# Another order of the seven down-projection products, weight operands prepared one head later, and a shorter opening lag

### What does this kernel compute?

```python
x = layernorm(x + attention(x, wq, wk, wv, wo))     # 16 heads of 128, rotary embedding on half of each head
gate = silu(((wq_gate - 128) * s_gate) @ x)         # integer weights, 5632 hidden units
up   =      ((wq_up   - 128) * s_up  ) @ x
x = layernorm(x + ((wq_down - 128) * s_down) @ (gate * up))
```

### What does the change do?

Four things change together. The down products run in the order M7, M5, M4, M3, M1, M2, M6 instead of M7, M5, M4, M2, M3, M1, M6; the operands in `HS`, the table `W_OF`, the destinations of the evictions and the residual loads follow it, so that the rows of the first half of each token half (`c_row(1, ...)`) are complete after passes 8 and 9 instead of 10 and 11. In the last pass, the reciprocal and the normalization of a row (`last_row`) are put on VectorE's queue after the first tile of the next row. The down weights are loaded, shifted and combined in heads 2 to 12 instead of 1 to 11, so that the first two loads start in head 2 instead of in head 0. In the opening, the second pair stays 4 slices behind in the first half and 2 in the second half, and all of its first half is issued before the second half begins.

```diff
--- before.py
+++ after.py
@@ -28,8 +28,8 @@
 NWU = 22
 NWS = 12
 NAS = 6
-PRODUCTS = ("M7", "M5", "M4", "M2", "M3", "M1", "M6")
-W_OF = (4, 6, 0, 5, 1, 2, 3)
+PRODUCTS = ("M7", "M5", "M4", "M3", "M1", "M2", "M6")
+W_OF = (4, 6, 0, 1, 2, 5, 3)
 C_SHIFT = 24.0
 ASCL = 1.0 / math.sqrt(HD)
 EPS = 1e-5
@@ -524,9 +524,6 @@
             g.wait_ge(pe_pro, 12)
             wv_load(1)
             wk_load(2)
-            g.wait_ge(pe_job, 2)
-            wp_load(0)
-            wp_load(1)
             for h in range(1, NH - 1):
                 if h >= 2:
                     g.wait_ge(pe_job, JOB_OF["K", h - 1, 3] + 1 if h >= 3 else 1)
@@ -536,16 +533,16 @@
                 else:
                     g.wait_ge(pe_job, JOB_OF["Q", h - 1, 3] + 1)
                 wq_load(h + 1)
+                if 3 <= h <= 13:
+                    wp_store(2 * (h - 3))
                 if 2 <= h <= 12:
-                    wp_store(2 * (h - 2))
-                if 2 <= h <= 11:
-                    wp_load(2 * (h - 1))
+                    wp_load(2 * (h - 2))
                 g.wait_ge(pe_job, JOB_OF["V", h, 3] + 1)
                 wv_load(h + 1)
+                if 3 <= h <= 13:
+                    wp_store(2 * (h - 3) + 1)
                 if 2 <= h <= 12:
-                    wp_store(2 * (h - 2) + 1)
-                if 2 <= h <= 11:
-                    wp_load(2 * (h - 1) + 1)
+                    wp_load(2 * (h - 2) + 1)
                 if h == 13:
                     g.wait_ge(wps_st, 16 * NWU)
                     for i in range(2):
@@ -603,12 +600,12 @@
             for i in range(3):
                 g.wait_ge(x1f_st[i], x1_stored(NT, i))
             g.wait_ge(dve_hs, 10 * NQ)
-            xc_load(0, 0, 2, 1)
-            xc_load(8, 1, 2, 1)
-            xc_load(16, 0, 1, 2)
-            xc_load(24, 1, 1, 2)
-            xc_load(32, 0, 1, 1)
-            xc_load(40, 1, 1, 1)
+            xc_load(0, 0, 1, 2)
+            xc_load(8, 1, 1, 2)
+            xc_load(16, 0, 1, 1)
+            xc_load(24, 1, 1, 1)
+            xc_load(32, 0, 2, 1)
+            xc_load(40, 1, 2, 1)
             xc_load(48, 1, 2, 2)
             xc_load(56, 0, 2, 2)
 
@@ -625,24 +622,34 @@
                     if di == NDI - 1:
                         mm.then_inc(pe_pro, 1)
 
-            LAG = 4
-            for step in range(2 * NDI + LAG):
-                half, di = divmod(step - LAG, NDI)
-                if step == LAG:
+            def first_pair(half, di):
+                if di == 0:
+                    t.wait_ge(wk_ld[0], 16)
+                    t.wait_ge(wv_ld, 16)
+                    if half == 1:
+                        t.wait_ge(act_pro, 4)
+                pro_pair((WK[0], WV), 0, half, di)
+
+            def second_pair(half, di):
+                if di == 0:
                     t.wait_ge(wq_ld[0], 16)
                     t.wait_ge(wk_ld[1], 16)
-                if step == LAG + NDI:
-                    t.wait_ge(dve_pro, 4)
-                if step >= LAG:
-                    pro_pair((WQ[0], WK[1]), 4, half, di)
-                half, di = divmod(step, NDI)
-                if step == 0:
-                    t.wait_ge(wk_ld[0], 16)
-                    t.wait_ge(wv_ld, 16)
-                if step == NDI:
-                    t.wait_ge(act_pro, 4)
-                if step < 2 * NDI:
-                    pro_pair((WK[0], WV), 0, half, di)
+                    if half == 1:
+                        t.wait_ge(dve_pro, 4)
+                pro_pair((WQ[0], WK[1]), 4, half, di)
+
+            for di in range(NDI):
+                if di >= 4:
+                    second_pair(0, di - 4)
+                first_pair(0, di)
+            for di in range(NDI - 4, NDI):
+                second_pair(0, di)
+            for di in range(NDI):
+                if di >= 2:
+                    second_pair(1, di - 2)
+                first_pair(1, di)
+            for di in range(NDI - 2, NDI):
+                second_pair(1, di)
 
             def job_matmul(G, di):
                 kind, h, c = JOBS[G]
@@ -877,9 +884,9 @@
                 if s + 1 < NU:
                     expo(s + 1)
                 r = s % 32
-                if 1 <= h <= 11 and r in (5, 6, 8, 9, 20, 21, 22, 24):
+                if 2 <= h <= 12 and r in (5, 6, 8, 9, 20, 21, 22, 24):
                     u, c = divmod((5, 6, 8, 9, 20, 21, 22, 24).index(r), 4)
-                    u += 2 * (h - 1)
+                    u += 2 * (h - 2)
                     rw = WPR[u % 2][:, c * 1024:(c + 1) * 1024]
                     sc.wait_ge(wp_ld[u % 2], 16 * (u // 2 + 1))
                     sc.activation(rw, rw, AF.Identity, bias=-128.0, scale=1.0).then_inc(act_wp, 1)
@@ -972,8 +979,8 @@
             first_of(3, 1, 2, 1.0)
             first_of(4, 2, 1, 1.0)
             first_of(5, 2, 1, 1.0)
-            first_of(6, 2, 2, -1.0)
-            first_of(7, 2, 2, -1.0)
+            first_of(6, 2, 2, 1.0)
+            first_of(7, 2, 2, 1.0)
 
             def rows_normal(k, i, th):
                 r = c_row(i, th, 0)
@@ -1090,10 +1097,10 @@
                         v.wait_ge(pe_l, m - 1)
                     v.tensor_tensor(ACCB[m % 2], ACC[m % 2][:, 0:512], ACC[m % 2][:, 512:1024],
                                     AL.add).then_inc(dve_acc, 1)
-                if 1 <= h <= 11 and r in (13, 14, 16, 17):
-                    w_operands(2 * (h - 1), (0, 13, 14, 16, 17).index(r))
-                if 1 <= h <= 11 and r in (26, 28, 29, 30):
-                    w_operands(2 * (h - 1) + 1, (0, 26, 28, 29, 30).index(r))
+                if 2 <= h <= 12 and r in (13, 14, 16, 17):
+                    w_operands(2 * (h - 2), (0, 13, 14, 16, 17).index(r))
+                if 2 <= h <= 12 and r in (26, 28, 29, 30):
+                    w_operands(2 * (h - 2) + 1, (0, 26, 28, 29, 30).index(r))
                 for kind, hr, c in ropes_in(h, r):
                     if kind == "Q" and (kind, hr, c) in JOB_OF:
                         v.wait_ge(act_job, JOB_OF[kind, hr, c] + 1)
@@ -1225,15 +1232,15 @@
                     v.wait_ge(dve_cc, n + 1)
                     v.scalar_tensor_tensor(h_op(m, 2), yz[:, 512:1024], SUC[:, ht1:ht1 + 1],
                                            YZ[0][:, 512:1024], AL.mult, AL.mult).then_inc(dve_ht, 1)
-                    v.scalar_tensor_tensor(h_op(m, 4), yz[:, 1024:1536], SUC[:, ht0:ht0 + 1],
+                    v.scalar_tensor_tensor(h_op(m, 3), yz[:, 1024:1536], SUC[:, ht0:ht0 + 1],
                                            YZ[0][:, 1024:1536], AL.mult, AL.mult).then_inc(dve_ht, 1)
                     v.wait_ge(dve_ht, 4 * m + 3)
                     v.tensor_tensor(h_op(m, 0), A12[m % 2], h_op(m, 2), AL.subtract).then_inc(dve_hs, 1)
-                    v.tensor_tensor(h_op(m, 3), A21[m % 2], h_op(m, 2), AL.add).then_inc(dve_hs, 1)
+                    v.tensor_tensor(h_op(m, 5), A21[m % 2], h_op(m, 2), AL.add).then_inc(dve_hs, 1)
                     v.wait_ge(dve_ht, 4 * m + 4)
-                    v.tensor_tensor(h_op(m, 1), h_op(m, 4), A12[m % 2], AL.add).then_inc(dve_hs, 1)
-                    v.tensor_tensor(h_op(m, 5), h_op(m, 4), h_op(m, 2), AL.add).then_inc(dve_hs, 1)
-                    v.tensor_tensor(h_op(m, 6), A21[m % 2], h_op(m, 4), AL.subtract).then_inc(dve_hs, 1)
+                    v.tensor_tensor(h_op(m, 1), h_op(m, 3), A12[m % 2], AL.add).then_inc(dve_hs, 1)
+                    v.tensor_tensor(h_op(m, 4), h_op(m, 3), h_op(m, 2), AL.add).then_inc(dve_hs, 1)
+                    v.tensor_tensor(h_op(m, 6), A21[m % 2], h_op(m, 3), AL.subtract).then_inc(dve_hs, 1)
 
             def evict(n, i, j, op, i2=0, j2=0):
                 th = n % 2
@@ -1292,49 +1299,56 @@
             evict(3, 1, 1, AL.subtract)
             evict(4, 1, 1, AL.add)
             evict(5, 1, 1, AL.add)
-            evict(6, 2, 1, AL.add)
+            evict(6, 1, 2, AL.add)
             v.wait_ge(sd_ld, 16)
-            finish(0, 6, 2, 1)
-            evict(7, 2, 1, AL.add)
-            finish(8, 7, 2, 1)
-            evict(8, 2, 2, AL.add, 1, 2)
-            finish(16, 8, 1, 2)
-            evict(9, 2, 2, AL.add, 1, 2)
-            finish(24, 9, 1, 2)
-            evict(10, 2, 2, AL.add, 1, 1)
-            finish(32, 10, 1, 1)
-            rows_moments(0, 1, 0, 40)
-            evict(11, 2, 2, AL.add, 1, 1)
-            finish(40, 11, 1, 1)
-            rows_moments(1, 1, 1, 48)
+            finish(0, 6, 1, 2)
+            evict(7, 1, 2, AL.add)
+            finish(8, 7, 1, 2)
+            evict(8, 2, 2, AL.add, 1, 1)
+            finish(16, 8, 1, 1)
+            rows_moments(0, 1, 0, 24)
+            evict(9, 2, 2, AL.add, 1, 1)
+            finish(24, 9, 1, 1)
+            rows_moments(1, 1, 1, 32)
+            evict(10, 2, 2, AL.subtract, 2, 1)
+            finish(32, 10, 2, 1)
+            evict(11, 2, 2, AL.subtract, 2, 1)
+            finish(40, 11, 2, 1)
             for t8 in range(8):
                 scale_add(48 + t8, 11, 2, 2, 1, *divmod(t8, 2))
```

(43 more changed lines are left out.)

### What does the profiler show before the change?

How to read it: one execution, slowest core, us unless ns; L and a number is a source line. 1 busy time by engine, 2 the same in 40 slices (tenths; PEclk the granted TensorE clock), 3 DMA queues, 4 the chain that set the end, 5 groups by cost and what they waited for, 6 DMA issues and landing times.

```text
span 3053.2 us, 43258 instructions; the slowest of 8 cores (3029.3 to 3053.2 us)
## 1 busy us (share of the span) xinstructions
PE 2956.2 (97%) x13792; PEld 1334.0 (44%) x13792; DVE 2073.7 (68%) x2642; ACT 1113.5 (36%) x1419; POOL 467.2 (15%) x486
## 2 busy tenths in 40 slices
PE   6799999999999998999999999999999999999987
PEld 2344444444444443444444444444444444444433
DVE  1677778888887676437888888888888840115666
ACT  0566666666765555222222222222222211111022
POOL 1000000001000000001333333323333310001110
PEclk9999999999999999999999999999999999999998
DMA  9557767877764556995886656666696644446686
GB/s 156 73 87 140 140 128 135 137 130 129 157 127 78 77 88 163 230 256 141 151 153 127 126 121 124 125 133 123 126 223 125 127 115 152 152 152 207 207 246 240
DMA packets 232841, 444.74 MB, mean 146 GB/s; under 512 B 91056, under 2 KB 146608, under 8 KB 212784
## 3 DMA queue, kind: packets, MB, share of 16 engines
q0 software_dynamic: 46240, 218.65, 41.0%
q1 hardware_dynamic: 184656, 210.76, 25.6%
q10 hardware_dynamic: 1728, 12.58, 1.0%
HBM read 455.42 MB, written 126.75 MB: 191 GB/s over the span
## 4 chain that ended last, share of the span: by engine, by line
PE 86%; DMA 7%; DVE 3%; issue 1%; ACT 1%; POOL 0%; SPq 0%; DVEq 0%; ACTq 0%; POOLq 0%
PE PS L650 17%; PE PS L816 14%; PE PS L742 7%; PE PS L718 6%; PE PS L667 6%; PE PS L793 5%; PE PS L804 5%; PE PS L799 5%; PE PS L785 5%; PE PS L778 5%; PE PS L768 5%; PE PS L772 5%; DMA AB<-AB 4%; PE PS L622 2%; DMA AB<-x1f 1%
## 5 line engine op out<-in xcount | busy, mean ns | idle before, releaser
L650 PE MATMUL PS<-AB 128*128 128x512 bf16 x2816 | 690.1, 380 | 1.2 <-DVE AB L1035 1.2
L865 ACT ACTIVATE AB<-PS 128x1024 bf16<-128x1024 f32 x512 | 523.7, 1025 | 375.8 <-PE PS L667 346.3
L816 PE MATMUL PS<-AB 128*128 128x512 bf16 x2464 | 538.8, 382 | 15.7 <-DMA AB<-a_sp 13.5
L1086 DVE TENSOR_TENSOR AB<-AB 128x1024 f32<-128x1024 f32 x384 | 468.5, 1220 | 123.4 <-ACT AB L865 116.3
L650 PEld LDWEIGHTS PS<-AB 128*128 128x128 bf16 x2816 | 271.7, 98 | 321.7 <-issue 5.3
L816 PEld LDWEIGHTS PS<-AB 128*128 128x128 bf16 x2464 | 242.2, 98 | 312.2 <-issue 26.1
L908 ACT COPY AB<-PS 128x512 f32<-128x512 f32 x264 | 154.1, 586 | 542.8 <-PE PS L768 399.5
L718 PE MATMUL PS<-AB 128*128 128x512 bf16 x1024 | 307.0, 382 | 18.6 <-DMA AB<-AB 14.0
L667 PE MATMUL PS<-AB 128*128 128x512 bf16 x1024 | 307.1, 382 | 0.0
L1250 DVE TENSOR_TENSOR AB<-AB,PS 128x512 f32<-128x512 f32 x88 | 59.4, 684 | 247.5 <-PE PS L816 242.4
L742 PE MATMUL PS<-AB 128*128 128x512 bf16 x1024 | 221.3, 379 | 0.0
(11 more groups left out here) (97 smaller groups left out, 3018.0 us busy)
## 6 DMA issues: line engine op xcount, KB each, us to landing
AB<-wg_c POOLq DMA_DIRECT2D x44, 1024.0 KB, 10.3
AB<-wu_c POOLq DMA_DIRECT2D x44, 1024.0 KB, 9.4
a_sp<-AB SPq DMA_DIRECT2D x44, 896.0 KB, 8.4
AB<-w_sp SPq DMA_DIRECT2D x77, 512.0 KB, 6.4
AB<-a_sp SPq DMA_DIRECT2D x154, 256.0 KB, 3.8
w_sp<-AB POOLq DMA_DIRECT2D x22, 1280.0 KB, 14.2
AB<-wd_c POOLq DMA_DIRECT2D x22, 1024.0 KB, 12.6
AB<-rl_sp SPq DMA_DIRECT2D x64, 256.0 KB, 6.3
```

Of the source, the lines that this page charges most:

```text
L650: mm = t.matmul(bank(6 + G % 2)[:, 0:512], w[:, di * 128:(di + 1) * 128], XT[:, di * 2048 + c * 512:di * 2048 + (c + 1) * 512], start=(di ...
L816: return t.matmul(bank(bk)[:, 0:512], AS[(n * NKG + kg) % NAS][:, o * 512 + tt * 128:o * 512 + (tt + 1) * 128], WS[(n // 2 * NKG + kg) % N ...
L865: sc.activation(P[u % NP], bank(2 * (u % 2), 2)[:, 0:1024], AF.Exp, bias=-C_SHIFT, scale=ASCL).then_inc(act_exp, 1)
L1086: v.tensor_tensor(ACC[m % 2], ACC[m % 2], P[s % NP], AL.add).then_inc(dve_acc, 1)
```

### How fast was the old version?

| what | value |
|---|---|
| time, median of 3 runs | 3043.61 us (3042.93 to 3044.5) |
| profiled execution, its own time | 3054.76 us |
| span of its slowest core (core 7) | 3053.2 us |
| spans of the eight cores | 3029.3 to 3053.2 us |
| TensorE matmul busy | 2956.2 us, 97% |
| VectorE busy | 2073.7 us, 68% |
| ScalarE busy | 1113.5 us, 36% |
| DMA moved | 444.74 MB, 146 GB/s on average |
| chain that ended last | TensorE 86%, DMA 7%, VectorE 3% |

### What was predicted before the run?

The prediction took TensorE to bound the kernel almost everywhere, with gains where it waits: 9 + 2 + 8 + 3 = 22 us off 3043.6 us, about 3022 us, with 3010 to 3036 us in 8 of 10 cases.

### What happened to the run time?

Change in run time: -0.6%.

The change made the kernel faster. The ratio of after to before is 0.994, with a 95% interval of 0.9926 to 0.9955. Its executions took 3022.42 to 3034.43 us, beside 3042.28 to 3046.75 us before. The medians over all seven runs, 3034.43 and 3044.5 us, also hold executions in which one die ran at a lower clock; the ratio and the times given here leave those out. In a second comparison the ratio was 0.9911 (0.9879 to 0.9943). The forecast of 3022 us and its range of 3010 to 3036 us held.

What follows compares the result with a forecast made beforehand.

Steps and rivals of the forecast that it cites:

- The weight loads: First heads: moving the first two down-weight loads to head 2 takes back 9 us of TensorE's wait for VectorE's sums.
- The sum: Whole kernel: 9 + 2 + 8 + 3 = 22 us gained, all on the path that sets the end.
- The strongest way to the other side: Stores stall pass 9 for 13 us, the 10.6 us broadcast wait moves to another head: 3052 us; slower had chance 0.02.
- The opening: Opening: the second pair's four slices run while ScalarE empties the banks, covering a 2.2 us wait; 2 us gained.
- The closing passes: 2930 to 2960 us: about 13 us lost; storing finished rows two passes earlier takes back 8 us.
- The last pass: Last pass: the first reciprocal's 2.13 us wait falls behind the next tile, later rows hide shorter ones; 3 us gained.

Runs made afterwards that it cites:

- second comparison: The kernel after, unchanged, run again beside the kernel before on one chip: ratio 0.9911 (0.9879 to 0.9943), executions of 3023.32 to 3031.63 us.

### Why was the prediction right, and which terms were mis-sized?

The time came out in the range, and for the main reason given. The main cause is the two loads of down weights, 1024 KB each, that ran during the first head. While they ran, the broadcast of the softmax reciprocals from DRAM took 21.2 us to land instead of 3.5 us; VectorE waited 10.6 us for it in the middle of its queue, and TensorE waited for the sums behind it. Moving the preparation of the weights by one head, alone, brought the first head from 65.4 to 53.5 us, the 16 heads from 1099.2 to 1083.0 us and the kernel to 0.9946 of its time (0.9925 to 0.9968). Putting only the two loads back into the changed kernel made the first head 64.6 us long again instead of 55.0, with the wait back on every core. The rival, that the operand work of ScalarE and VectorE in the second head was what cost, is ruled out by that run, which left this work where it had been moved to. Not separated is a third load, of 512 KB, that stood behind the two in their queue and ran beside the broadcast whenever they did.

Point by point:

- The weight loads were forecast at 9 us, from the longest wait of TensorE for the sums (9.7 us). For the first head, where the forecast looked, that was right: it became 10.4 us shorter in the whole change and 11.9 us with this part alone. But the 16 heads gained 16.2 us with this part alone. The sum left out a second gain, 3.9 us in head 13. There, before, TensorE waited for a transpose of V, which took 17.4 us to land while four loads of output weights ran. With the operands stored one head later these loads start later, and head 13 takes 69.6 us instead of 73.5. That this part brings it is shown: the two other runs that kept the old preparation had 72.6 and 72.8 us, all runs with the new one 69.6 to 69.8. That it comes by the later start of the four loads is argued from the order of the transfers; no run moved them alone.
- The lower clock is a small part of it. Between 100 and 160 us the granted clock was 0.91, 0.91 and 0.84 of full speed before the change, against 0.92, 1.00 and 1.00 after. These are means between its two levels, 2.4 and 1.2 GHz, and the lowest, 0.84, follows the 20 us in which TensorE was busy for only 12.38 us. At the 98 matmuls per 20 us that the full clock gives, the 75 + 60 + 71 matmuls of this stretch before take 42.0 us and took 45.7; the 88 + 89 + 93 after take 55.1 us and took 57.5. So about 3.6 us went to the clock before and 2.4 us after.
- The strongest way to the other side had the wait move with the loads to another head. It did not: behind 170 us VectorE never waited more than 3.5 us at once for a broadcast, on any core of the changed kernel. On core 1 the first two loads now start 28.6 us apart; in the first head they had started 0.5 us apart.
- The opening was forecast at 2 us and gave 3.7: with the shorter lag alone, the first scores came after 83.4 us instead of 87.1. The wait for ScalarE (2.2 us) went as forecast; the wait for VectorE at the second pair (1.3 us), which the sum had left out, shrank to 0.5 us too.
- The closing passes were forecast at 8 of about 13 us, with the stall moving to pass 9 as the way to the other side. This term failed in how it was counted. The stall did move: the slowest core lost 9.2 us in pass 9, where it had lost some 13 us in pass 11. Three cores, each the first of its pair to reach the passes, lost next to nothing (their passes took 536.2 to 537.1 us), so that the mean over the cores fell by 7.2 us, near the forecast; but the time is that of the slowest core. With the new order alone the kernel took 1.0024 of its time (0.9989 to 1.0058), and the changed kernel with the old order took 0.9934, against 0.9911 with the new one. On the mean of the cores that come second in their pair, the passes became 1.9 to 5.5 us shorter in the three comparisons with and without the order, on that of the first ones 9.0 to 11.6 us. The order is worth nothing to 6 us of the time, and the runs do not settle it closer.
- The last pass was forecast at 3 us. From the last matmul to the end it took 12.2 us instead of 15.3 on the mean of the cores, 3.1 us less, and stayed at 12.4 to 12.6 us in the three other runs that had the new closing rows; the three other runs with the old rows had 14.5 to 15.6 us. No run had the new rows alone.
- The sum, 22 us, lies between what two comparisons measured: 18 us (3043.6 x 0.006) and 27 us (0.0089 of the 3046 to 3057 us that before mostly took there). It was right partly by luck, because two errors cancel: 7 us too little for the shift of the weights, 4 of them outside the first head, and 2 to 8 us too much for the closing passes on the slowest core.

### What carries over to other kernels?

A small transfer on which an in-order engine waits can cost far more than its bytes when large loads run beside it. Look at the time to landing of that one transfer in the stretch of the large loads (a median over several hides it: 14.0 us here for one of 21.2 and one of 6.9), and move the large loads before moving anything else. An edit that moves transfers also moves those queued behind them: compare every head or stage, not only the one that the edit was made for. And a gain in one stage must be read on the cores that end last, not on the mean: a reordering that frees half of the cores may leave the time where it was.

### What did the runs show of the hardware?

The two cores of a pair (0 and 1, 2 and 3, 4 and 5, 6 and 7) did not end together, which the forecast had not counted on. In the profiled execution of the kernel after, the spans were 3003.3 and 3020.9, 3019.8 and 3006.2, 2999.5 and 3015.8, 3020.0 and 2999.7 us, a gap of 14 to 20 us in each pair, and which core is the slower one changes from execution to execution. In pass 9, both cores of pair 0 and 1 had their DMA engines busy at 0.97 or more, but the one that came first moved 365 to 411 GB/s in the ten microseconds in which it normalized its rows and the next, without a gap, while the other was down to 140 GB/s in ten microseconds and lost 9.2 us. The Trainium skill, "HBM Reference", section "Specifications (TRN2)", says that the two NeuronCores of a domain share its bandwidth, about 358 GB/s for each when both stream. The split by pairs agrees with a shared memory; an even share is not what these windows show, with 411 GB/s on one core and 140 on the other (each core's windows count from its own start). No run here shows what it is that the two share, since no run had one core of a pair alone. Why one core of a pair reaches the passes later is also open: the later one has the longer heads (1083.4 to 1088.8 us against 1077.0 to 1080.7 in the kernel after), after an opening that is 1.0 to 3.5 us longer, so the gap begins in these stages.

A transfer that has to land soon is delayed by large loads in flight beside it. The first broadcast of reciprocals, 256 KB, took 3.5 to 5.8 us on the eight cores of the kernel after, and 19.8 to 24.9 us before, when two loads of 1024 KB and one of 512 KB had been issued within a few microseconds of it and the DMA engines were busy at 0.90 or more from 114 to 134 us (core 7). In heads 2 to 12 of the kernel after, where the loads of down weights start 25 us or more apart, the broadcasts took at most 12.1 us.
